# Triangle solve of a delta-rule mixer moved into its projection block, in two groups of batches

## The diff under test

- The solve is part of the projection block. Group 0 (batches 0 to 3) is loaded at the end of iteration 2 into memory that `raw` held, cut to its strict triangle by POOL, scaled by -beta, and its columns 1 to 9 are solved by DVE before `normalize` of pair 3; columns 10 to 30 come after it. Group 1 is loaded after the Gram store of pair 3 and solved behind group 0. Each group is stored on its own.
- Per pair, PE does mid and local convolution of channel half 0, then `turn_back`, then the local convolution of half 1, then the Gram products, then the mid convolution of half 1 (before: mid 0, `turn_back`, mid 1, local 0, local 1, Gram products).
- The shifted copies are fetched in two halves by channel half: half 0 once the first two convolutions of the pair before are done, half 1 once all four are done. There are 16 DMAs per pair in place of 8, each with half the bytes.
- In the scan, the k loads of chunks 0 and 1 are issued by ACT's queue in place of SP's.

```diff
-def block_mixer_project(core):
+def block_mixer_project_and_solve(core):
...
+        row_beta = sb("row_beta", [P, NGROUP, CHUNK])
+        T = raw[:].rearrange("p a c b n -> p (a c b n)")[:, 0:NGROUP * CHUNK * CHUNK]\
+            .rearrange("p (g i j) -> p g i j", g=NGROUP, i=CHUNK)
+        inverse = squares[:, 0:2, :].rearrange("p x (i j) -> p (x i) j", j=CHUNK)
+        product = squares[:, 2, :]
...
-                units += [("m", 4 * i + x) for x in range(4)] + [("g", 2 * i + x) for x in range(2)]
+                units += [("m", 4 * i + x) for x in range(3)] + [("g", 2 * i + x) for x in range(2)]
+                units += [("m", 4 * i + 3)]
...
+                def shift(i, c):
                     sp.wait_ge(v_stored, 32 * (i + 1))
                     if i:
-                        sp.wait_ge(lm_done, 4 * i)
-                    for b in range(2):
-                        for j in range(4):
-                            sp.dma_start(shifted[j * CHUNK:(j + 1) * CHUNK, b, :, LEAD - j:LEAD - j + SEQ],
-                                         scratch.v_t[2 * i + b].rearrange("(q r) n -> r q n", r=CHUNK))\
-                                .then_inc(shifted_in, 16)
+                        sp.wait_ge(lm_done, 4 * (i - 1) + 2 + 2 * c)
+                    quads = slice(c * QUADS, (c + 1) * QUADS)
+                    for j in range(4):
+                        for b in range(2):
+                            sp.dma_start(shifted[j * CHUNK:(j + 1) * CHUNK, b, quads, LEAD - j:LEAD - j + SEQ],
+                                         scratch.v_t[2 * i + b].rearrange("(q r) n -> r q n", r=CHUNK)[:, quads, :])\
+                                .then_inc(shifted_in[c], 16)
...
+                def load_triangles(g):
+                    sp.wait_ge(gram_out, 16 * (NPAIR if g else NPAIR - 1))
+                    sp.wait_ge(conv_ready, BETA * NPAIR)
+                    for h in range(MH):
+                        sp.dma_start(T[slice(h, P, MH), g, :, :], scratch.gram[g * GB:(g + 1) * GB, :, :, :, h, :]
+                                     .rearrange("b u c i j -> (b u c) i j")).then_inc(rows_in[g], 16)
+
+                def store_solved(g):
+                    sp.wait_ge(solved, g + 1)
+                    for b in range(GB):
+                        sp.dma_start(scratch.solved.rearrange("n h j b i -> (n h) j b i")[:, :, g * GB + b, :],
+                                     inverse[b * NCH * MH:(b + 1) * NCH * MH, :, :]).then_inc(solved_out, 16)
...
                 for i in range(NPAIR):
                     store(i)
                     if i + 1 < NPAIR:
-                        shift(i + 1)
+                        store_v_t(i + 1)
+                        shift(i + 1, 0)
+                    if i >= NPAIR - 2:
+                        load_row_betas(i - (NPAIR - 2))
                     store_rest(i)
-                for s in (v_out, k_out, gram_out):
+                    if i >= NPAIR - 2:
+                        load_triangles(i - (NPAIR - 2))
+                    if i + 1 < NPAIR:
+                        shift(i + 1, 1)
+                for s in (v_out, k_out):
                     sp.wait_ge(s, 16 * NPAIR)
...
+                for g in range(NGROUP):
+                    store_solved(g)
+                sp.wait_ge(solved_out, 16 * B)
...
+                def cut_triangles(g):                              # POOL
+                    pool.wait_ge(rows_in[g], 16 * 2 * MH)
+                    nc.gpsimd.affine_select(out=T[:, g, :, :], in_=T[:, g, :, :], compare_op=ALU.is_gt, fill=0.0,
+                                            base=0, pattern=[[1, CHUNK], [-1, CHUNK]], channel_multiplier=0)\
+                        .then_inc(triangles_cut, 1)
...
                 for i in range(NPAIR):
+                    if i == NPAIR - 1:
+                        cut_triangles(0)
                     pool.wait_ge(sums_ready, i + 1)
...
+                def begin_solve(g):                                # DVE
+                    dve.wait_ge(triangles_cut, g + 1)
+                    nc.vector.scalar_tensor_tensor(T[:, g, :, :], T[:, g, :, :], -1.0, spread(row_beta[:, g, :], CHUNK),
+                                                   ALU.mult, ALU.mult)
+                    dve.drain()
+
+                def solve_columns(g, columns):
+                    for j in columns:
+                        n = CHUNK - 1 - j
+                        prod = product[:, 0:n * j].rearrange("p (i c) -> p i c", i=n)
+                        nc.vector.tensor_tensor(prod, spread(T[:, g, j + 1:, j], j),
+                                                T[:, g, j, 0:j].unsqueeze(1).to_broadcast([P, n, j]), ALU.mult)
+                        dve.drain()
+                        nc.vector.tensor_tensor(T[:, g, j + 1:, 0:j], T[:, g, j + 1:, 0:j], prod, ALU.add)
+                        dve.drain()
+
+                def finish_solve(g):
+                    if g:
+                        dve.wait_ge(solved_out, 16 * GB * g)
+                    nc.vector.tensor_tensor(inverse, T[:, g, :, :].rearrange("p i j -> p j i"),
+                                            spread(row_beta[:, g, :], CHUNK), ALU.mult)
+                    dve.drain()
+                    nc.vector.tensor_copy(inverse.rearrange("p j i -> p (j i)")[:, slice(0, CHUNK * CHUNK, CHUNK + 1)],
+                                          row_beta[:, g, :]).then_inc(solved, 1)
...
+                    if i == NPAIR - 1:
+                        begin_solve(0)
+                        solve_columns(0, range(1, 10))
                     if now:
                         normalize(i)
...
+                solve_columns(0, range(10, CHUNK - 1))
+                finish_solve(0)
+                begin_solve(1)
+                solve_columns(1, range(1, CHUNK - 1))
+                finish_solve(1)
...
                         long_conv(i, 0)
+                        long_conv(i, 1)
                         turn_back(i)
-                        for x in range(1, 4):
-                            long_conv(i, x)
+                        long_conv(i, 2)
                         grams(i)
-def block_mixer_solve(core):
...
+                        long_conv(i, 3)
...
+                for n in range(2):                                 # ACT, in the scan block
+                    for h in range(MH):
+                        act.dma_start(k[by_head(h), n, :, :], scratch.k[:, n, :, h, :].rearrange("b t d -> t b d"))\
+                            .then_inc(loaded[n], 16)
```

More of the change, by code:

```diff
@@ L1533, in block_mixer_project @@
     QUADS = P // CHUNK
+    NGROUP = B * NCH * MH // P
+    GB = B // NGROUP
     LEAD = 4 * MID_GROUPS - 1
@@ L1538, in block_mixer_project @@
     UNITS = BETA + 1
+    MID_UNITS = (0, 3)
     with ExitStack() as ctx:
@@ L1575, in block_mixer_project @@
         v_stored = core.semaphore("mp_v_t_stored")
-        shifted_in = core.semaphore("mp_shifted_in")
+        shifted_in = [core.semaphore(f"mp_shifted_{c}_in") for c in range(KC)]
         v_turned = core.semaphore("mp_v_turned")
@@ L1593, in block_mixer_project @@
         gram_out = core.semaphore("mp_gram_stored")
+        triangles_cut = core.semaphore("mp_triangles_cut")
+        rows_in = [core.semaphore(f"mp_triangle_rows_{g}_in") for g in range(NGROUP)]
+        solved = core.semaphore("mp_triangles_solved")
+        solved_out = core.semaphore("mp_solved_stored")
         def iteration(i):
@@ L1617, in _, with store_v_t @@
                     sp.dma_start(dst[:], dram[n]).then_inc(weights_in, 16)
-                def shift(i):
+                def store_v_t(i):
                     sp.wait_ge(silu_ready, BETA * i + KC)
@@ L1649, in store_rest, with load_row_betas @@
                                  gram[:].rearrange("p t h j -> p t (h j)")).then_inc(gram_out, 16)
+                def load_row_betas(g):
+                    for n, s in enumerate(beta_out):
+                        sp.wait_ge(s, 16 * (NPAIR // 2 if g or n == 0 else NPAIR // 2 - 1))
+                    for h in range(MH):
+                        sp.dma_start(row_beta[slice(h, P, MH), g, :], scratch.beta[g * GB:(g + 1) * GB, h, :, :])\
+                            .then_inc(rows_in[g], 16)
+                def load_triangles(g):
[9 more added lines that the diff above has]
+                                     inverse[b * NCH * MH:(b + 1) * NCH * MH, :, :]).then_inc(solved_out, 16)
                 sp.wait_ge(consts, 1)
-                shift(0)
+                store_v_t(0)
+                for c in range(KC):
+                    shift(0, c)
                 for i in range(NPAIR):
@@ L1655, in _ @@
                     if i + 1 < NPAIR:
-                        shift(i + 1)
+                        store_v_t(i + 1)
+                        shift(i + 1, 0)
+                    if i >= NPAIR - 2:
+                        load_row_betas(i - (NPAIR - 2))
                     store_rest(i)
-                for s in (v_out, k_out, gram_out):
+                    if i >= NPAIR - 2:
```

(31 more changed lines are left out.)

## The computation

```python
def delta_rule_chunkwise(q, k, v, beta):
    c = CHUNK                                   # 32
    q = l2norm(q); k = l2norm(k)
    v = v * beta[..., None]; kb = k * beta[..., None]
    ...
    T = -jnp.einsum('bhnid,bhnjd->bhnij', kbc, kc)
    T = jnp.where(tri_strict, T, 0.0)
    for i in range(1, c):
        T = T.at[..., i, :i].add(jnp.einsum('bhnj,bhnji->bhni', T[..., i, :], T[..., :, :i]))
    T = T + jnp.eye(c, dtype=T.dtype)
    u = jnp.einsum('bhnij,bhnjd->bhnid', T, vc)
    w = jnp.einsum('bhnij,bhnjd->bhnid', T, kbc)
    # then a scan over the chunks: attn, u_i = ui - wi S, o_i, S = S + k^T u_i
# beside it: q, k, v are projected, convolved (4 taps) and passed through silu;
# v also goes through two long depthwise convolutions of 7 ("local") and 25 ("mid") taps
```

## The kernel as it stood

| | us |
|---|---|
| median of 3 runs | 2018.07 (2016.91 to 2019.35) |
| profiled execution | 2022.79 |
| its span | 2021.1 |
| first shifted copies of pair 0 issued | 893.9 |
| last gram products of pair 3 on PE | 1034.19 |
| last Gram store issued | 1036.37 |
| first load of the solve block issued | 1040.44 |
| solve block, DVE at work | 1051.46 to 1097.34 |
| scan block, first load issued | 1107.57 |
| whole span: PE, DVE, ACT busy | 78%, 46%, 32% |

### One profiled run, no edit

The page is one execution under the profiler, slowest core; times in us unless marked ns, Lnnn a source line. Parts: engine busy times, 40 slices in busy tenths (PEclk is TensorE's granted clock), DMA queues, the critical chain, the costliest instruction groups (busy, mean ns, idle before and its releaser), DMA issues. The chain is left out here.

```text
span 2021.1 us, 35841 instructions
## 1 busy us (share of the span) xinstructions
PE 1584.1 (78%) x13318; PEld 1141.4 (56%) x13338; DVE 931.4 (46%) x2339; ACT 653.2 (32%) x1704; POOL 427.3 (21%) x482
## 2 busy tenths in 40 slices
PE   6999999985888599959940667885488548999985
PEld 3667777763555478724410552444244427999974
DVE  3566666652334355557626214664355251222216
ACT  2434444431333265624410114340244202333320
POOL 2445555531000100022110000111100063111112
PEclk9999999996899699979975878887588758999997
DMA  6771111101000400033421331000100344555533
GB/s 216 230 229 43 43 43 43 43 22 39 1 1 1 141 1 1 1 79 100 111 64 28 88 77 55 1 1 0 46 1 1 123 163 156 181 182 182 182 122 112
DMA packets 134226, 159.40 MB, mean 79 GB/s; under 512 B 55456, under 2 KB 106056, under 8 KB 132776
## 3 DMA queue, kind: packets, MB, share of 16 engines
q1 hardware_dynamic: 130648, 147.73, 24.9%
q0 software_dynamic: 3408, 9.38, 1.3%
HBM read 99.13 MB, written 41.16 MB: 69 GB/s over the span
## 5 line engine op out<-in xcount | busy, mean ns | idle before, releaser
L3059 ACT ACTIVATE eb_hidden<-PS,eb_tile_bias 128x128 f32<-128x128 f32 x312 | 89.2, 368 | 225.9 <-PE PS L3298 225.9
L3298 PEld LDWEIGHTS PS<-eb_xt,eb_up 128*128 128x128 f32 x1248 | 154.1, 195 | 4.8 <-DVE eb_xt L3162 0.9
L3298 PE MATMUL PS<-eb_xt,eb_up 128*128 128x128 f32 x1248 | 154.7, 278 | 0.5 <-DVE eb_xt L3162 0.5
L3309 PE MATMUL PS<-eb_down,eb_hidden 128*128 x624 | 147.4, 379 | 0.0
L474 PE MATMUL PS<-XT,sa_wqk 128*128 128x256 f32 x512 | 130.7, 400 | 13.3 <-DMA sa_wqk<-in_sa_wqk 12.4
L325 ACT ACTIVATE sa_probs<-PS,sa_neg_max 128x128 f32<-128x128 f32 (+1 forms) x256 | 104.1, 422 | 62.1 <-DVE sa_neg_max L385 61.6
L3309 PEld LDWEIGHTS PS<-eb_down,eb_hidden 128*128 128x128 f32 x624 | 112.6, 190 | 12.1
L269 POOL TENSOR_TENSOR sa_swapped<-sa_swapped,sa_sin 128x512 f32<-128x512 f32 x64 | 88.3, 1379 | 131.0 <-DMA sa_swapped<-sa_raw 131.0
L3186 DVE TENSOR_SCALAR eb_yrow<-PS,eb_row_weight 128x256 f32<-128x256 f32 x39 | 18.9, 484 | 208.9 <-PE PS L3309 208.9
L474 PEld LDWEIGHTS PS<-XT,sa_wqk 128*128 128x128 f32 x512 | 94.5, 194 | 35.8 <-DMA sa_wqk<-in_sa_wqk 12.4
L3024 POOL DMA_INDIRECT eb_pairs<-eb_yrow,eb_row_to_i x39 | 37.4, 960 | 243.4 <-DVE eb_yrow L3186 243.4
(11 more groups left out here) (444 smaller groups left out, 3432.0 us busy)
## 6 DMA issues: line engine op xcount, KB each, us to landing
eb_up<-in_eb_up SPq DMA_DIRECT2D x39, 1024.0 KB, 5.6
eb_rows_in<-empty_rows SPq DMA_DIRECT2D x18, 1040.0 KB, 7.3
sa_swapped<-sa_raw SPq DMA_DIRECT2D x256, 64.0 KB, 2.0
mp_shifted<-mixer_v_t SPq DMA_DIRECT2D x32, 256.0 KB, 6.7
eb_down<-in_eb_down SPq DMA_DIRECT2D x8, 1024.0 KB, 16.5
eb_xrow<-eb_rows_in SPq DMA_DIRECT2D x39, 130.0 KB, 4.5
eb_pair<-eb_pairs SPq DMA_DIRECT2D x8, 512.0 KB, 4.2
ea_up<-in_ea_up SPq DMA_DIRECT2D x8, 384.0 KB, 7.5
```

The source lines that it names most:

```text
L3059: nc.scalar.activation(hidden[:, h % 2, m, :], half_banks(h)[:, m, :], ACT.Relu, bias=tile_bias[:, h // 2, n:n + 1])
L3298: last = mm(half_banks(h)[:, m, :], up[:, j % UB, c, (h % 2) * (HB // 2) + m, :], xt[:, j % 2, c, :], start=c == 0, stop=c == KC - 1)
L3309: last = mm(PS[:, 4 + j % 2, a * D:(a + 1) * D], hidden[:, h % 2, m, a * P:(a + 1) * P], down[:, bass.ds(e, 1), (h % 2) * (HB // 2) + m, : ...
```

## Timing with the edit

The edit saved 1.5% of the run time.

The changed kernel took 1990.08 us (median of 4, 1989.73 to 1990.86) where the kernel before, beside it, took 2018.71 us (2016.91 to 2024.76): ratio 0.9854, 95% interval 0.9833 to 0.9874, which is 29 us less (25 to 34). On a second chip it took 1989.10 us against 2023.27 us: ratio 0.9838, 0.9816 to 0.9861, 33 us less (28 to 37).

The account below looks back on a forecast made before the run. Bound: a stretch without overlap before the scan, its new path VectorE's solve. Scan starting near 1075 instead of 1107.6 (32.5 us) plus about 2.5 from k on ScalarE's queue: 35 us less, 1983 us, range 1974 to 1997.

Parts of the forecast that it names:

- VectorE's chain sets the end, not TensorE's, and group 1's triangles wait for VectorE: Solve in the projection: the new path is VectorE's; group 1's triangles in place by 1037, before VectorE reaches them.
- One group costs 24.5 us for its columns, two together 14 us more than one pass: Solve columns on VectorE: half the elements but as many instructions, about 24.5 us a group against 35.0 for both today.
- Columns 1 to 9 go mostly into the wait ahead of normalising, which ends 2 us later: Group 0's first columns (6.7 us) and scaling mostly fill VectorE's 5.9 us wait; normalising ends near 1020 instead of 1017.8.
- Scaling a group costs 1.3 us, transposing and finishing it 2.2: VectorE's work around the columns: 1.3 us to scale group 1, 2.2 to transpose and finish each group (3.70 for two today).
- VectorE ends 199.2 us after the projection's first instruction: End of VectorE's solve: from normalising near 1020, then 18, 2.2, 1.3, 24.5 and 2.2 us, reaching 1068.
- Half the stores save half their issue, 6.8 us from VectorE's end to the scan: Solve to scan: the last four stores need half of 6.8 us, plus 3.4 us after them; scan starts near 1075.
- ScalarE's queue for k saves 2.5 us at the scan's start: Scan's first 8.2 us, issue of loads for the most part, lose about 2.5 with k on ScalarE's queue.
- Sum of 35: Whole kernel: scan starting 32.5 us earlier, plus about 2.5 at its start, gives 35 us less, so 1983 us.
- The way to a slower kernel, TensorE at half clock through the scan and a late load: Scan's 71.8 us become 109 and group 0's load lands 5 us late: 2025 us; slower given 0.03.

## Afterwards

### Why the prediction was right, and where its sum was off

The measured cause: the triangle solve, 46 us of VectorE alone between two block hand-overs, is part of the projection now. The stretch from the end of normalising (scaling the last pair's keys) to the scan's first load fell from 89.8 to 54.8 us, and the scan's first load came 31.1 us earlier. Of these, 22.4 were there in a kernel that solves all triangles in one pass behind the last Gram store: 10.3 because PE's new order and the halved copies bring that store forward, 6.2 because no block ends between it and the solve and fewer loads follow it, 4.6 because VectorE scales and finishes the triangles in fewer passes, 1.3 in the stores. Splitting the solve into two groups, the first begun ahead of normalising, brought the other 8.7. Put in alone, the moved solve (with k on ScalarE's queue) brought 15.5 us to the scan's first subtraction, PE's order with the halved copies 7.9, both 32.1. The whole kernel went from 2018.71 to 1990.08 us (ratio 0.9854, 25 to 34 us less), on a second chip by 33 us.

The forecast was 35 us less, 1983 us. Point by point:

- *VectorE's chain sets the end, not TensorE's, and group 1's triangles wait for VectorE.* Held. The cut of group 1 ended at 1040.14, VectorE began to scale it at 1043.46, without idle time. These triangles were in place at 1038.9, or 1037.9 on the clock of the trace before, where 1037 was forecast.
- *One group costs 24.5 us for its columns, two together 14 us more than one pass.* Held: 24.7 us (1044.75 to 1069.42), and the median product took 351 ns for half the elements where it had taken 542. The Trainium skill, VectorE: DVE Perf Modes, section on the TRN2 errata, states for a float32 tensor_tensor add a time of (N + 151)/0.96 ns. An estimate by it is 407 ns at 240 elements, where the trace has 0.41 us, and 189 ns at 30, where it has 0.19 us; the trace agrees.
- *Columns 1 to 9 go mostly into the wait ahead of normalising, which ends 2 us later.* The mechanism held, the size was short: normalising ended 3.9 us later, 2.8 in a second trace. With nothing ahead of it, it still ended 1.3 us later, as the last sum of squares had come late by as much (139.6 us after the projection's first instruction instead of 138.3). All six traces with the new order of PE's work and the halved copies have it at 138.7 to 139.8, both with the old order at 138.2 and 138.3. The work ahead cost another 2.6 us. Without that work the scan came 5.3 us later.
- *Scaling a group costs 1.3 us, transposing and finishing it 2.2.* Held: 1.22 to 1.27 and 2.15 us.
- *VectorE ends 199.2 us after the projection's first instruction* (1068 on the clock of the trace before). It ended at 201.9: 1.7 us of the 2.7 are the later normalising (3.9 us for 2.2); another 1.0 us is one add of 84 elements that took 1.25 us instead of 0.25 while POOL cut the second group's triangles.
- *Half the stores save half their issue, 6.8 us from VectorE's end to the scan.* 5.8 us: 1.0 better.
- *ScalarE's queue for k saves 2.5 us at the scan's start.* This term was mis-sized, and 2.5 was worked out from no row. 1.1 us were saved between the kernel before and the changed one, and 1.5 lay between the changed kernel's second trace and the kernel with k alone back on SP; a kernel that had k on SP all along started its scan in 7.0 us, as fast as the changed one. The forecast took the issue of loads as what sets the scan's start. The issue did get shorter: the load of the solved triangles, which ends the wait, was issued 1.9 us behind the scan's first load instead of 5.8. But the first subtraction then came 5.2 us behind that issue instead of 2.4, so landing took back 2.9 of the 3.9 us. The Trainium skill, DMA: Bandwidth & Descriptors, section on issuing engines, says that DMAs begun on several engines save only the sequencers' time; the trace agrees with that.
- *Sum of 35.* 32.1 and 33.1 us at the scan's first subtraction in the two traces of the changed kernel. The first comparison's medians are 28.6 us apart and the second's 34.2; the kernel before spread over 8 us within the first, and the unchanged code ahead of the mixer varied by 8 us over eight traces (863.0 to 871.1). The first comparison's gain is 6.4 us under the forecast's 35; 2 to 3 of these are terms of the sum, and the rest is within that spread. The program behind the scan's first subtraction took 905.3 us before and 903.7 and 902.8 after, so nothing was lost there. (TensorE's idle stretch ahead of the scan was 72.0 us, not 73: the last Gram products take 1.4 us from 1034.2 on. The sum does not use it.)
- *The way to a slower kernel, TensorE at half clock through the scan and a late load.* Neither came. The granted clock behind the scan's first subtraction was 0.79 against 0.76, and group 0's triangles had landed when POOL cut them at 1010.54, before the sum of squares ended at 1011.60. A late load is a real price, though: in the kernel that fetched the copies whole and ahead of it, the cut came at 1017.93, TensorE waited 11.47 us for normalising, and with the old order of the Gram products the scan started 17 us later than in the changed kernel.

### What to carry to other kernels

When a serial stage of one engine is moved under another stage, find the engine's own idle slots, feed the first group's loads ahead of bulk copies in the issuing queue, and bring the last input forward; moving the stage alone gave half of what it gave with the order (15.5 of 32.1 us). How much of it is overlap is worth a run of its own: here the kernel with no solving ahead of the last Gram store had 22.4 of the 31.1 us, from an earlier input, a missing hand-over and fewer passes. Splitting a solve of many short instructions doubles its fixed cost (here about 0.24 us of each instruction's pitch): it pays as long as more than the added time runs where the engine would have waited, here 22.7 us of waits filled for 16 us of work; the last stores, of one group only, start the next stage 3 us sooner besides. Take the gain from positions counted from the stage's first instruction, as whole times of equal code may differ by several us.

### What the runs showed of the hardware

A VectorE instruction with two SBUF inputs waits while POOL cuts triangles. In the changed kernel's timeline:

```profile
1038.65 0.25 DVE L1882 TENSOR_TENSOR mp_squares<-mp_raw 128x84 f32<-128x84 f32 x1
1038.88 1.26 POOL L1730 TENSOR_SCALAR_AFFINE_SELECT mp_raw<-mp_raw 128x1024 f32<-128x1024 f32 x1 [20.47 <-DMA mp_raw<-mixer_gram]
1038.98 1.25 DVE L1885 TENSOR_TENSOR mp_raw<-mp_raw,mp_squares 128x84 f32<-128x84 f32 x1
```

The add takes 1.25 us where its twin in group 1 takes 0.25, and it ends with POOL's select. The changed kernel's second trace shows it too:

```profile
1030.96 1.26 POOL L1730 TENSOR_SCALAR_AFFINE_SELECT mp_raw<-mp_raw 128x1024 f32<-128x1024 f32 x1 [20.19 <-DMA mp_raw<-mixer_gram]
1031.05 1.26 DVE L1885 TENSOR_TENSOR mp_raw<-mp_raw,mp_squares 128x84 f32<-128x84 f32 x1
```

With nothing of group 0 ahead of normalising, the instruction that met the select was another one, a product of 234 elements, and took 1.29 us instead of 0.40. The Trainium skill, SBUF — State Buffer, section on who interferes with whom, states that a VectorE instruction with two SBUF inputs contends with a GpSimd instruction that reads SBUF, that the shared ports are an exclusive lock, and that the order of issue decides who blocks. For the select the three traces agree. A reduction of VectorE, which has one input, ran beside the first select (1010.54 to 1011.80) and took its usual 2.29 us. The reverse shows in the second trace as well: POOL's add of 32 elements took 1.21 us instead of 0.24 while VectorE's scaling, which also has two SBUF inputs, ran for 1.23. Not every POOL instruction blocks: beside its power function of 32 elements, 6.30 us from 1012.11 on with both inputs in SBUF, VectorE's products and adds kept 0.20 to 0.35 us, the durations that they have in group 1. There the measurement differs from the page, and it decides.
